# Setup of a two-layer graph attention kernel: ScalarE normalises x and evicts T, GpSimd takes no whole tiles, G in fp16 by its inner index, w1 late

## The diff under test

- Wq and Wk are loaded in halves, x's first group between them; Wv comes next, and w1 is loaded after x's last group, into x's buffer. It is split and folded with linear_i and linear_j in the last two groups, by ACT and DVE alone.
- All eight transposed banks of Wq and Wk are evicted as fp16 high (ACT) and low (DVE) parts. G is 48 fp16 matmuls with the inner index outermost, in place of 16 fp32 ones.
- The fold of bk with Wq moves from PE to DVE, and goes through DRAM to become a row.
- ACT normalises h (Relu with scale and bias), then copies its high part; DVE's `ln_apply` is gone. POOL makes the bias and does nothing else in a group.
- ACT evicts T from PSUM (`t_high`), DVE makes its low part (`t_low`), which POOL did.
- The order of work and of loads is new, and the groups of ACT and DVE are unrolled.

```diff
-        wt_ps, g_ps, fold_ps, v_ps, t_ps = bank[2:8], bank[2:6], bank[6], bank[0:4], bank[4:8]
+        wt_ps, g_ps, v_ps, t_ps = bank[4:8] + bank[0:4], bank[4:8], bank[0:4], bank[4:8]
...
-            load_w(0, wq)
...
-            load_w(1, wk)
-            load_xg(0, 0)
+            for a in range(2):
+                load_half(0, wq, a)
             load_xg(0, 0)
+            for a in range(2):
+                load_half(1, wk, a)
+            load_w(wv, wraw[2], wv_in)
+            load_xg(1, 1)
             for b, row in ((bq, bq_row), (bk, bk_row)):
                 sp.dma_start(row, b.partition_broadcast(P)).then_inc(b_rows_in, 16)
-            load_w(2, wv)
-            load_xg(1, 1)
-            load_w(3, w1)
...
+            transpose_h(0)
+            transpose_h(1)
+            reload_xg(2)
             for g in range(NG):
-                group(g, g % 2, g + 2 < NG, g + 4 < NG)
+                if g == 0:
+                    store_t(g)
+                if g + 3 < NG:
+                    reload_xg(g + 3)
+                if g + 2 < NG:
+                    transpose_h(g + 2)
+                if g == NG - 3:
+                    sp.wait_ge(xg_used, NT - Q)
+                    load_w(w1, w1raw, w1_in)
+                if g > 0:
+                    store_t(g)
...
-                if g == NG - 3:
+                if g == NG - 2:
                     sp.wait_ge(xg_used, NT)
                     sp.wait_ge(wij_ok, 1)
                     load_row(0)
...
+            def row_scales(g):
+                pool.wait_ge(x_stats, g + 1)
+                step_n.inc(nc.gpsimd.tensor_scalar(rstd[:, :], mv[:, :, 1], EPS, None, op0=ALU.add))
+                step_n.inc(nc.gpsimd.tensor_scalar(nbias[:, :], mv[:, :, 0], -1.0, None, op0=ALU.mult))
+                settle()
+                step_n.inc(nc.gpsimd.tensor_tensor(rstd[:, :], rstd[:, :], mhalf[:, :], ALU.pow))
+                settle()
+                nc.gpsimd.tensor_tensor(nbias[:, :], nbias[:, :], rstd[:, :], ALU.mult).then_inc(rstd_ok, 1)
...
+            def h_high(g, q):
+
+                act.wait_ge(rstd_ok, g + 1)
+                nc.scalar.activation(xg[:, g % 2, q], xg[:, g % 2, q], ACT.Relu, scale=rstd[:, q:q + 1],
+                                     bias=nbias[:, q:q + 1]).then_inc(h_ok, 1)
+                if g > 0:
+                    act.wait_ge(ht_in[q], 16 * g)
                 act.wait_ge(h_ok, Q * g + q + 1)
...
+                nc.scalar.activation(hs[:, q, 0], xg[:, g % 2, q], ACT.Copy).then_inc(h_hi, 1)
...
+            def t_high(g, c):
+
+                act.wait_ge(t_mm, C * g + c + 1)
+                if g > 0 or c >= 2:
+                    act.wait_ge(t_lo, C * g + c - 1)
+                nc.scalar.activation(ttmp[c % 2], t_ps[c][:, :], ACT.Identity, scale=1.0 / G_UP, bias=u_half[:, c:c + 1])\
+                    .then_inc(t_tmp, 1)
+                if c == 0 and g > 0:
+                    act.wait_ge(t_out, 16 * g)
+                act.wait_ge(t_tmp, C * g + c + 1)
+                nc.scalar.activation(tst[:, :, 0, c, :], ttmp[c % 2].rearrange("p (q n) -> p q n", q=Q),
+                                     ACT.Copy).then_inc(t_hi, 1)
 
             for q in range(Q):
-                h_high(0, 0, q)
-            w_high(2, wvp, wv_hi)
-            for c in range(C - 2):
+                if q == Q // 2:
+                    w_high(wv_in, wraw[2], wvp, wv_hi)
+                h_high(0, q)
+            for c in range(C):
                 g_high(c)
             for q in range(Q):
-                h_high(1, 1, q)
...
+                h_high(1, q)
+                v_high(0, q)
+            act.wait_ge(u_ok, 1)
+            for c in range(C):
+                t_high(0, c)
+            for q in range(Q):
+                h_high(2, q)
+            for g in range(1, NG):
...
+                if g == NG - 2:
+                    w_high(w1_in, w1raw, w1p, w1_hi)
+                for q in range(Q):
+                    v_high(g, q)
+                    if g + 2 < NG:
+                        h_high(g + 2, q)
+                for c in range(C):
+                    t_high(g, c)
...
+            for n in range(C):
+                wt_low(n)
+            stats_of(0)
+            for n in range(C, 2 * C):
+                wt_low(n)
+            for q in range(Q):
+                if q == Q // 2:
+                    dve.wait_ge(wv_hi, 1)
+                    split_low(wraw[2], wvp, wv_lo)
+                h_low(0, q)
+            dve.wait_ge(b_rows_in, 16 * 2)
+            fold_row(wraw[0], bk_row, w2col)
+            dve.sem_inc(w2_ok, 1)
+            stats_of(1)
+            for c in range(C):
+                g_low(c)
+            fold_row(wraw[1], bq_row, u_half)
...
+            for q in range(Q):
+                h_low(1, q)
+                v_low(0, q)
+            for q in range(Q):
+                r_of(0, q)
+            for c in range(C):
+                t_low(0, c)
+                r_of(1, c)
+            stats_of(2)
+            for q in range(Q):
+                h_low(2, q)
+            for q in range(Q):
+                r_of(2, q)
+            for g in range(1, NG):
+                if g + 2 < NG:
+                    stats_of(g + 2)
                 for q in range(Q):
                     v_low(g, q)
...
+                    if g + 2 < NG and q >= 1:
+                        h_low(g + 2, q - 1)
+                        r_of(g + 2, q - 1)
+                if g + 2 < NG:
+                    h_low(g + 2, Q - 1)
+                    r_of(g + 2, Q - 1)
                 for c in range(C):
...
+                    t_low(g, c)
...
+                if g == NG - 2:
+                    dve.wait_ge(w1_hi, 1)
+                    split_low(w1raw, w1p, w1_lo)
+                    for n in range(2):
+                        fold_lin(n)
...
+            for d in range(C):
+                pe.wait_ge(wt_lo, C + d + 1)
+                for c in range(C):
+                    o = slice(c * P, (c + 1) * P)
+                    ins = split_mm(g_ps[c][:, :],
+                                   lambda e: ((wt[:, 0, 0, e, o], wt[:, 0, 1, e, o]), (wt[:, 1, 0, e], wt[:, 1, 1, e])),
+                                   (d,), first=d == 0, last=d == C - 1)
+                    if d == C - 1:
+                        ins.then_inc(g_mm, 1)
```

More of the change, by code:

```diff
@@ L116, in build @@
         mhalf = sb("mhalf", [P, Q], f32)
-        bkcol = sb("bkcol", [P, C], f32)
+        nbias = sb("nbias", [P, Q], f32)
+        w2col = sb("w2col", [P, C], f32)
         u_half = sb("u_half", [P, C], f32)
@@ L172, in build @@
         out_rows = out.rearrange("(t p) d -> t p d", p=P)
-        w_in = [sem(f"w{m}_in") for m in range(4)]
-        b_rows_in, bkcol_in, lin_in, bv_in = sem("b_rows_in"), sem("bkcol_in"), sem("lin_in"), sem("bv_in")
-        w1lin_ok, wij_ok = sem("w1lin_ok"), sem("wij_ok")
+        wqk_in = [[sem(f"w{m}{a}_in") for a in range(2)] for m in range(2)]
+        wv_in, w1_in = sem("wv_in"), sem("w1_in")
+        b_rows_in, lin_in, bv_in = sem("b_rows_in"), sem("lin_in"), sem("bv_in")
+        wij_ok = sem("wij_ok")
         ident_ok, consts_ok, ident_0, u_ok = sem("ident_ok"), sem("consts_ok"), sem("ident_0"), sem("u_ok")
-        wt_mm, wt_act, wt_dve, bkb_ok = sem("wt_mm"), sem("wt_act"), sem("wt_dve"), sem("bkb_ok")
-        g_mm, fold_mm, g_hi, g_lo, fold_ok = sem("g_mm"), sem("fold_mm"), sem("g_hi"), sem("g_lo"), sem("fold_ok")
+        wt_mm, wt_hi, wt_lo = sem("wt_mm"), sem("wt_hi"), sem("wt_lo")
+        g_mm, g_hi, g_lo = sem("g_mm"), sem("g_hi"), sem("g_lo")
+        w2_ok, w2_out, w2_in = sem("w2_ok"), sem("w2_out"), sem("w2_in")
         r_ok = sem("r_ok")
@@ L306, in transpose_h, with reload_xg, store_t @@
                         hs[:, q].rearrange("p a n -> p (a n)")).then_inc(ht_in[q], 16)
-            def reload_xg(g, par):
+            def reload_xg(g):
                 sp.wait_ge(xg_used, Q * (g - 1))
[L310 to L322, removed]
+                load_xg(g, g % 2)
+            def store_t(g):
                 sp.wait_ge(t_lo, C * g + C)
@@ L520, in _ @@
[L520 to L527, removed]
@@ new lines, in _ @@
+            row_scales(0)
+            pool.wait_ge(w2_ok, 1)
+            with nc.allow_non_contiguous_dma(reason="a vector of D floats, a feature to a partition"):
+                pool.dma_start(w2_dram.rearrange("c p -> p c"), w2col[:, :]).then_inc(w2_out, 16)
+            row_scales(1)
+            pool.wait_ge(w2_out, 16)
+            pool.dma_start(w2b[:, :], w2_dram.rearrange("c p -> (c p)").partition_broadcast(P)).then_inc(w2_in, 16)
+            for g in range(2, NG):
+                row_scales(g)
@@ L567, in _ @@
         def _(act):
-            for n in range(C + C // 2):
+            for n in range(2 * C):
                 act.wait_ge(wt_mm, n + 1)
-                nc.scalar.activation(wt[:, n // C, n % C], wt_ps[n % 6][:, :], ACT.Copy).then_inc(wt_act, 1)
-            def h_high(g, par, q):
```

(159 more changed lines are left out.)

77 lines of the change are left out of this document (11 added, 66 removed).

## What the kernel has to compute

```python
# x (4096, 512), adj (4096, 4096), all weights (512, 512)
h = relu(layernorm(x))
a = (h @ Wq + bq) @ (h @ Wk + bk).T / sqrt(512) + adj + adj
x = x + softmax(a) @ (h @ Wv + bv)
h = relu(layernorm(x))                                   # layer 1: 8 heads of 64 features
wh = (h @ weight).reshape(n, 8, 64)
e = leaky_relu((wh * linear_i).sum(2)[:, None] + (wh * linear_j).sum(2)[None], 0.2)
e = e + ((1.0 - adj) * -1e10)[:, :, None]
x = x + einsum('ijh,jhf->ihf', softmax(e, axis=1), wh)
```

## The kernel as it stood

| | us |
|---|---|
| median of 3 runs | 1670.75 (1668.08 to 1672.67) |
| the profiled execution | 1671.67 |
| its span | 1669.8 |
| PE busy | 1630.9 (98%), 7476 instructions |
| DVE busy | 1029.6 (62%), 2508 instructions |
| ACT busy | 445.1 (27%), 975 instructions |
| POOL busy | 169.9 (10%), 188 instructions |

### Profiler output for the unedited kernel

One profiled execution on the slowest core, in us unless ns is written; L12 is line 12 of the kernel. 1 busy time (PEld: TensorE's weight loads), 2 busy tenths in 40 slices (PEclk: granted clock), 3 DMA queues, 4 the chain that ended last, 5 costly groups with the idle time before them and its releaser, 6 DMA issues.

```text
span 1669.8 us, 24692 instructions
## 1 busy us (share of the span) xinstructions
PE 1630.9 (98%) x7476; PEld 738.1 (44%) x7476; DVE 1029.6 (62%) x2508; ACT 445.1 (27%) x975; POOL 169.9 (10%) x188
## 2 busy tenths in 40 slices
PE   7999999999999999999999999999999999999986
PEld 3344444444444444444444444444444444444432
DVE  6988586556555555666665656655655555556634
ACT  3133322222222222222222222222222222222314
POOL 2333300000000000000000000000000000000034
PEclk9999999999999999999999999999999999999997
DMA  7555455655555555555545555555555555555679
GB/s 239 126 145 145 132 154 125 125 123 121 121 122 118 124 124 132 132 132 130 125 121 128 119 130 132 122 129 119 118 121 121 118 124 121 132 132 126 178 233 353
DMA packets 414149, 232.52 MB, mean 139 GB/s; under 512 B 343968, under 2 KB 343968, under 8 KB 413984
## 3 DMA queue, kind: packets, MB, share of 16 engines
q1 hardware_dynamic: 411408, 223.43, 55.0%
q0 software_dynamic: 2560, 8.39, 1.4%
q10 hardware_dynamic: 144, 0.26, 0.0%
HBM read 115.08 MB, written 33.56 MB: 89 GB/s over the span
## 4 chain that ended last, share of the span: by engine, by line
PE 90%; DVE 5%; POOL 2%; issue 1%; DMA 1%; ACT 0%; POOLq 0%; SPq 0%; DVEq 0%; ACTq 0%
PE bank L1083 89%; POOL v L551 1%; DVE h1t L750 1%; DVE stats L727 1%; DVE rows L738 1%; DVE rows L743 1%; DMA v<-wh_scratch,idx_all 0%; POOL rstd L507 0%; PE bank L1096 0%; DMA v<-in_L_gnn_Wq_dram 0%; DVE wijf L800 0%; DVE v L755 0%; DMA h1t<-h1s 0%; DVE h1t L836 0%; DVE w1p L791 0%
## 5 line engine op out<-in xcount | busy, mean ns | idle before, releaser
L1083 PE MATMUL bank<-v,work 128*128 128x512 f16 x3072 | 693.5, 379 | 0.0
L1083 PE MATMUL bank<-ht,tb 128*128 128x512 f16 x3072 | 693.1, 379 | 0.0
L1083 PEld LDWEIGHTS bank<-ht,tb 128*128 128x128 f16 x3072 | 300.6, 98 | 362.5
L1083 PEld LDWEIGHTS bank<-v,work 128*128 128x128 f16 x3072 | 300.5, 98 | 362.1 <-DMA work<-gmat 0.3
L949 DVE CUSTOM_DVE_ANT_0 rows<-bank,rows 128x512 f32<-128x512 f32 x256 | 174.6, 682 | 345.9 <-PE bank L1083 345.8
L623 ACT ACTIVATE rows<-rows,shift 128x512 f32<-128x512 f32 x256 | 181.4, 709 | 408.5 <-DVE shift L959 408.5
L867 DVE SCALAR_TENSOR_TENSOR gmat<-rows,gmat 128x512 f16<-128x512 f32 x256 | 195.6, 765 | 3.6 <-ACT gmat L657 3.6
L943 DVE MAX8 cm<-rows 128x8 f32<-128x512 f32 x256 | 175.6, 686 | 0.2 <-DVE r_all L862 0.2
L946 DVE FIND_INDEX8 ci<-cm,rows 128x8 uint32<-128x512 f32 x256 | 175.3, 685 | 0.0
L657 ACT ACTIVATE gmat<-rows 128x512 f16<-128x512 f32 x256 | 154.8, 616 | 14.7 <-DMA work<-gmat 11.8
L643 ACT ACTIVATE whs<-bank 128x512 f32<-128x512 f32 x32 | 19.1, 597 | 405.6 <-PE bank L1083 405.6
(11 more groups left out here) (102 smaller groups left out, 677.9 us busy)
## 6 DMA issues: line engine op xcount, KB each, us to landing
rows<-in_adj_dram SPq DMA_DIRECT2D x256, 256.0 KB, 3.1
rows<-in_x_dram SPq DMA_DIRECT2D x8, 1024.0 KB, 6.2
tt_scratch<-rows SPq DMA_DIRECT2D x8, 1024.0 KB, 5.3
tb<-tt_scratch SPq DMA_DIRECT2D x32, 256.0 KB, 2.6
xt<-in_x_dram SPq DMA_DIRECT2D x32, 256.0 KB, 3.0
out_dram<-x SPq DMA_DIRECT2D x32, 256.0 KB, 3.5
wh_scratch<-whs SPq DMA_DIRECT2D x30, 256.0 KB, 3.3
ht<-out_dram SPq DMA_DIRECT2D x15, 512.0 KB, 7.1
```

The source lines that it names most:

```text
L1083: ins = nc.tensor.matmul(dst, a, b, start=first and n == 0 and m == 0, stop=last and n == len(cs) - 1 and m == 2)
```

## Measured

Change in run time: -0.68%.

| | before | after |
|---|---|---|
| median | 1670.42 us (4 runs, 1668.08 to 1672.67) | 1658.78 us (4 runs, 1658.21 to 1659.47) |
| span of the profiled execution | 1669.8 us | 1656.2 us |
| PE busy | 1630.9 us | 1623.8 us |
| DVE busy | 1029.6 us | 1003.6 us |
| ACT busy | 445.1 us | 491.0 us |

The ratio is 0.9932, 95% interval 0.9916 to 0.9947: 11.6 us less. The two profiled executions took 1671.67 and 1659.05 us, so the times read from the two traces differ by about 1 us more than the medians do.

The account below looks back on a forecast made before the run. PE was taken to bound the setup (768 matmuls, about 163 us), leaving only its early waits to win: 7 us to group 0, 1.75 us of wait there, 2 to 3 us after, about 11 us gained, so 1659.5 us, range 1654 to 1667.

Parts of the forecast that it names:

- Only what comes before the last wait of PE can be won: Setup: PE has no gap from 107.23 us on, so only what comes before can be won.
- Group 0 ends near 47 instead of 55 us: Setup, first token group: group 0 ends near 47 us where it ended near 55 us.
- 7 us to group 0, 1.75 us of wait there: Start of setup: 7 us gained up to group 0, plus its 1.75 us PE wait.
- ends near 26: Setup, before group 0: G ends near 26 instead of 31 us.
- G's start near 16 us: Start of setup: Wk complete at 13.5 us, its transposes at 15.1, first half of G after two evictions at 16.
- the clock may fall in PE's gap between Wq and Wk: Start of setup: the clock may fall in the gap between Wq and Wk, costing some 2 us at most.
- fp16 G as a gain of 3.5 us of PE: Start of setup: fp32 G (13.90 us) is removed for 48 fp16 matmuls, 10.4 us at the usual pace.
- 2 to 3 us after: Setup behind group 0's start and its 1.75 us wait: 2 to 3 us gained.
- the 2.5 us of small waits: Setup before the change, after 32.4 us: some 2.5 us of small PE waits beside those of 1.75 and 3.74 us.
- 3 to 4 us of PE waits in group 2: Setup, group 2: x groups 2 and 3 normalised late, ScalarE holds group 1's v behind them; PE waits 3 to 4 us.
- The new shares of DVE and ScalarE fit beside PE: Setup, per group: DVE 14 us and ScalarE 12.4 us fit against 20.8 us of PE, except in the start.
- The rival, DVE's order and late w1 starving PE to 1678 us: Setup: DVE's order in groups 1 to 3 starves PE over 15 us, late w1 holds first adj row; slower, chance 0.04.

## Afterwards

### Why the prediction was right, and which terms were off

The prediction was 1659.5 us (1654 to 1667); the kernel after takes 1658.78 us. **The main cause is that GpSimd's two 4.5 us products of w1 with the linear rows no longer run beside VectorE (DVE) in the start of the setup.** With these two products left out of the kernel before, and nothing else changed but the input of two folds, it took 1662.03 us, against 1669.79 us of the kernel before beside it: 7.8 us, of 11.0 us from there to 1658.78 us. What is left, 3.3 us, is the rest of the setup: in the traces PE starts group 0 2.26 us earlier than in that kernel (27.96 against 30.22 us), and from there to the main part, the 32 steps over the scores, it takes 1.4 us less (167.54 against 168.95 us).

- **Only what comes before the last wait of PE can be won: right.** From the end of the setup to the opening of the last part's banks it is 1408.42 us before and after, to the hundredth. The length of the setup's matmuls was put at 163 us and is 165.8 us (16 blocks of 48 at 10.36 us), so the setup before ended at 208.25 and not 206 us; this is the same in both kernels and drops out of the difference.
- **"Group 0 ends near 47 instead of 55 us": 48.68 against 55.04 us.** The step that failed is the size of the front, "7 us to group 0, 1.75 us of wait there"; it was 4.45 and 1.91 us. G (the product of Wq and Wk^T) "ends near 26": it began at 15.75 us as forecast (16), but its 48 matmuls took 12.37 us, not 10.4. The first nine went at 0.43 us each. With T's low part on GpSimd, and with a product put back on GpSimd, the same 48 took 10.53 us and group 0 started at 26.66 and 25.91 us, so that term was right for some executions.
- **G's start near 16 us: right by two misses that cancelled.** Wk landed at 11.26 us, not 13.5, and its transposes took 3.67 us, all of them after that, not 1.6. With Wk loaded ahead of x, where PE had no long gap before them, the same transposes were 1.09 us for each half.
- **That the clock may fall in PE's gap between Wq and Wk, for 2 us at most: one trace's record shows the fall.** With a product put back on GpSimd, PE stood still for 3.32 us before Wk's transposes, and the granted clock was 0.50 from 11.5 to 14.5 us. The kernel after shows the same pace of these transposes with a recorded clock of 1.00, and its slow start of G, 1.8 us beyond 10.53 us, stood in no term of the sum. By these rows the two together are some 3 us, an estimate: 3.67 - 2.18 and 12.37 - 10.53 us.
- **fp16 G as a gain of 3.5 us of PE: mostly wrong in effect.** With G alone back in fp32 the kernel took 1658.95 us, the same. 0.78 us of PE's time goes to waiting for the first low part, and nearly two more to the slow pace where it occurs.
- **"2 to 3 us after": too small by half.** What PE lost behind group 0's v came to 6.4 us less (12.75 us gained up to the main part, 6.36 us of it up to group 0's T). Of this 5.60 us are in group 1, where DVE's 0.54 us operation had been held for 4.73 us beside the product, PE waited for 3.74 us and then ran at a granted clock of 0.50 for some 3 us. I had listed 3.74, about 2 and 2.5 us, 8.2 us in all, and took new waits of 3 to 4 us off them; that leaves 4 to 5 us, so the sum had dropped the 2.5 us of small waits, which did go.
- **"3 to 4 us of PE waits in group 2": 1.47 us.** The place was right and the chain too (statistics, GpSimd's scales, ScalarE's h ahead of v, v's low part), the size half of it. The two misses, some 2.4 us too much in front (8.75 against 6.36) and some 3.9 us too little behind it (2.5 against 6.4), partly cancelled; the total is better than its terms, by luck.
- **The new shares of DVE and ScalarE fit beside PE: right.** DVE 14.97 and ScalarE 12.20 us of 20 (forecast 14 and 12.4 for 20.8), w1's split and folds beside group 7 without a wait of PE.
- **T's low part off GpSimd had no term of its own.** With it put back there in the kernel after, GpSimd's tiles stretched VectorE operations of 0.69 us to 1.52 us, and PE took 1.87 us longer from group 0 to the main part; in that trace group 0 started 1.3 us earlier, which hid most of it, and the median time, 1658.28 us, does not show it.
- **Does ScalarE's normalisation matter by itself?** With a 4.5 us product put back on GpSimd in the kernel after, DVE was held again (3.43 us for a 0.69 us tile), and the time did not change (1658.14 us, runs from 1656.51 to 1660.75; setup 0.27 us longer): h's normalisation went on beside it on ScalarE, and DVE had slack behind it. So in the order of the kernel after, a product at this place is harmless. That this is because the head of the chain to v left DVE fits the rows; moving that head alone in the order of the kernel before was not run, nor was the first product put back.
- **The rival, DVE's order and late w1 starving PE to 1678 us:** nothing of it showed.

The Trainium skill, page "SBUF — State Buffer", section "Who interferes with whom", says that a VectorE instruction with two SBUF inputs contends with a GpSimd instruction that reads SBUF, and one in a 2-port mode with any, and that the one which issues first holds the shared ports for the whole instruction. The traces agree: where POOL (GpSimd) began 0.07 us ahead, DVE took 4.98 instead of 0.69 us; where DVE began 0.40 us ahead, its 2.29 us stayed and POOL took 6.26 instead of 4.50 us, which is 4.50 plus the 1.89 us that DVE had left, to 0.13 us. DVE's statistics, with one SBUF input, ran at their 2.46 us beside it. The normalisation that took 4.73 us has one whole tile as its input; in which mode it ran, no run here shows.

Still open: how the remaining 3.3 us divide between the fold taken off PE and the order of loads. An estimate from two traces: without the products the fold stood ahead of G from 12.98 to 16.49 us; in the kernel after with fp32 G there was none, and G began at 14.18 us, since Wk came later behind x. So the fold gives some 3.5 us and the later Wk takes some 1.2 us back. The fold was not undone alone.

### What to carry to other kernels

A long GpSimd instruction can hold a short VectorE one for its whole length (4.73 and 4.98 us here instead of 0.54 and 0.69), and what that costs is set by which one it meets: look for VectorE operations whose time is several times that of their group and see what stands behind them in the other engines' programs. Move the GpSimd work to a stretch where VectorE is not the head of the chain: that gained 7.8 us here. Where ScalarE carried that head, one such product cost nothing; whether moving the head alone would do was not run. When a load is moved up, check the program order of the engine that reads the result: here Wk 4 us earlier gave PE nothing, because DVE had other work ahead of it.

### What the runs showed of the hardware that I had not expected

- The pace of PE in the start differs between executions, and the record of the granted clock shows it in some and not in others. Windows of 1 us (PE, PEld, DVE, ACT, POOL, PEclk, DMA share, GB/s). The kernel after, in Wk's transposes and in G's slow and full stretch:

```profile
12.00:13.00 1.00, 1.00 (x6) 1.00 (x6) 0.85 (x3) 0.00 (x0) 0.00 (x0) 1.00 1.03 397
17.00:18.00 1.00, 1.00 (x4) 0.43 (x3) 0.67 (x2) 0.97 (x3) 0.00 (x0) 1.00 0.87 125
22.00:23.00 1.00, 1.00 (x7) 0.41 (x5) 1.00 (x1) 1.00 (x2) 0.00 (x0) 1.00 1.54 60
```

  The kernel after with a product on POOL, in the transposes:

```profile
12.00:13.00 1.00, 1.00 (x6) 1.00 (x6) 0.85 (x4) 0.00 (x0) 0.00 (x0) 0.50 1.05 393
```

  The kernel after with Wk ahead of x, in G's slow stretch:

```profile
17.00:18.00 1.00, 1.00 (x3) 0.30 (x2) 0.67 (x2) 0.52 (x1) 0.37 (x2) 0.50 1.12 330
```

  The transposes go at the same pace with 1.00 and with 0.50, and G's first matmuls too. So 1.00 in these first 20 us is not proof of full speed; matmuls per microsecond, 3 or 4 against 6 or 7, tell it. With T's low part on GpSimd, after gaps of PE of 3.92 and 0.77 us against 3.36 and 0.78 us in the kernel after, G's matmuls ran at full pace (10.53 us), and also with a product put back there, after 3.32 and 0.78 us; with Wk first, after one gap of 5.18 us, they took 12.95 us. What decides it stays open.
- Which of DVE and POOL is held by the other turns on tenths of a microsecond in their starts: 0.07 us one way in the kernel before, 0.40 us the other way without the second product. Whether this race also sets the spread of times is open. The kernel before ranged over 5.2 us in 13 runs (1666.52 to 1671.73), the one with the first product alone over 4.2 us in 10, the one without them over 1.15 us in 4; but the kernel before ranged over only 1.06 us in 7 other runs (1669.83 to 1670.89), and the kernel after with a product put back over 4.2 us in 4.
